# A language-model stack on one core: the feed-forward's down products two chunks behind, and no expert-sum steps at the mixer's end

## The edit

The three steps of the expert sum at the mixer's end go to the feed-forward, between the splitting of x and the first chunk. The third part of x is made by DVE instead of POOL, and the first chunk multiplies all of part one, then part two, then part three, each as soon as it is there. The down products follow two chunks behind gate and up; those of the last four chunks come after all gate and up products, the last two chunks of them token tile by token tile, and DVE begins its closing sums tile by tile. The buffers of the chunk's parts grow from 2 to 4, those of the product from 2 to 3, and one of a chunk's expert steps stands on DVE between the product and the first subtraction.

```diff
--- before.py
+++ after.py
-MIX_STEPS = MIX_SCAN + NT * (MIX_TOP + len(MIX_GROUPS) + MIX_OUT + MIX_NORM)
+MIX_STEPS = MIX_SCAN + NT * (MIX_TOP + len(MIX_GROUPS)) + (NT - 1) * (MIX_OUT + MIX_NORM)
 FFN = STEPS - MIX_STEPS - DELTA_CONV * QKV_T // 2 - DELTA_Z * 2 * NT - DELTA_LOOP
-FFN_STEPS = [FFN // FF_T + (c < FFN % FF_T) for c in range(FF_T)]
+FFN_FIRST = 3
+FFN_STEPS = [(FFN - FFN_FIRST) // FF_T + (c < (FFN - FFN_FIRST) % FF_T) for c in range(FF_T)]
...
                 square(NT - 1)
                 inverse(NT - 1)
-                beside.act(act, MIX_OUT)
                 spread(NT - 1)
-                beside.act(act, MIX_NORM)
...
-                beside.dve(dve, MIX_OUT)
                 residual(NT - 1)
-                beside.dve(dve, MIX_NORM)
                 normed(NT - 1)
...
                     beside.pool(pool, len(MIX_GROUPS) + (MIX_OUT + MIX_NORM if t >= 1 else 0))
-                beside.pool(pool, MIX_OUT + MIX_NORM)
...
+    LAG, LATE, DEEP = 2, 4, 4
...
-        f = sb("f_f", [P, 2, SEQ], F32, st)
-        fs = [sb(f"f_f{i}", [P, 2, SEQ], BF16, st) for i in range(3)]
+        f = sb("f_f", [P, 3, SEQ], F32, st)
+        fs = [sb(f"f_f{i}", [P, DEEP, SEQ], BF16, st) for i in range(3)]
...
-                sp.wait_ge(sem("f_d_mm"), FF_T)
+                sp.wait_ge(sem("f_out_mm"), NT)
...
-                pe.wait_ge(sem("f_x"), KT)
-
-                def down(c):
-                    pe.wait_ge(sem("f_f"), c + 1)
-                    if c == 0:
-                        pe.wait_ge(sem("f_down_in"), 16)
-                    for t in range(NT):
-                        for i in range(3):
-                            mm = nc.tensor.matmul(bank[t][:], fs[i][:, c % 2, t * P:(t + 1) * P], w_d[:, c, :],
-                                                  start=(c == 0 and i == 0), stop=(c == FF_T - 1 and i == 2))
-                    mm.then_inc(sem("f_d_mm"), 1)
+
+                def down(c, t):
+                    for i in range(3):
+                        mm = nc.tensor.matmul(bank[t][:], fs[i][:, c % DEEP, t * P:(t + 1) * P], w_d[:, c, :],
+                                              start=(c == 0 and i == 0), stop=(c == FF_T - 1 and i == 2))
+                    return mm
 
                 for c in range(FF_T):
                     if c >= 2:
                         pe.wait_ge(sem("f_prod"), c - 1)
-                    for w, z in ((w_g, 4), (w_u, 5)):
-                        for k in range(KT):
-                            for i in range(3):
-                                mm = nc.tensor.matmul(bank[z + 2 * (c % 2)][:], w[:, k, c * P:(c + 1) * P], xs[i][:, k, :],
-                                                      start=(k == 0 and i == 0), stop=(k == KT - 1 and i == 2))
+                    if c == 0:
+                        for i, ready in enumerate(("f_x0", "f_x1", "f_x")):
+                            pe.wait_ge(sem(ready), KT)
+                            for w, z in ((w_g, 4), (w_u, 5)):
+                                for k in range(KT):
+                                    mm = nc.tensor.matmul(bank[z][:], w[:, k, 0:P], xs[i][:, k, :],
+                                                          start=(k == 0 and i == 0), stop=(k == KT - 1 and i == 2),
+                                                          skip_group_check=True)
+                    else:
+                        for w, z in ((w_g, 4), (w_u, 5)):
+                            for k in range(KT):
+                                for i in range(3):
+                                    mm = nc.tensor.matmul(bank[z + 2 * (c % 2)][:], w[:, k, c * P:(c + 1) * P], xs[i][:, k, :],
+                                                          start=(k == 0 and i == 0), stop=(k == KT - 1 and i == 2))
                     mm.then_inc(sem("f_gu_mm"), 1)
-                    if c >= 1:
-                        down(c - 1)
-                down(FF_T - 1)
+                    if LAG <= c < FF_T - LATE + LAG:
+                        pe.wait_ge(sem("f_f"), c - LAG + 1)
+                        if c == LAG:
+                            pe.wait_ge(sem("f_down_in"), 16)
+                        for t in range(NT):
+                            mm = down(c - LAG, t)
+                        mm.then_inc(sem("f_d_mm"), 1)
+                for c in range(FF_T - LATE, FF_T - 2):
+                    pe.wait_ge(sem("f_f"), c + 1)
+                    for t in range(NT):
+                        down(c, t)
+                for t in range(NT):
+                    for c in (FF_T - 2, FF_T - 1):
+                        if t == 0:
+                            pe.wait_ge(sem("f_f"), c + 1)
+                        mm = down(c, t)
+                    mm.then_inc(sem("f_out_mm"), 1)
...
                 for j in range(KT):
                     act.wait_ge(sem("f_xT_mm"), j + 1)
                     nc.scalar.copy(xs[0][:, j, :], bank[j][:]).then_inc(sem("f_x0"), 1)
...
+                if before:
+                    before.act(act, FFN_FIRST)
 
                 for c in range(FF_T):
                     act.wait_ge(sem("f_gu_mm"), c + 1)
                     if c >= 2:
                         act.wait_ge(sem("f_prod"), c - 1)
                     A(gate[:, c % 2, :], bank[4 + 2 * (c % 2)][:], ACT.Silu, scale=col(m, "gs", c)).then_inc(sem("f_gate"), 1)
-                    first(c)
+                    act.wait_ge(sem("f_prod"), c + 1)
+                    if c >= DEEP:
+                        act.wait_ge(sem("f_d_mm"), c - DEEP + 1)
+                    nc.scalar.copy(fs[0][:, c % DEEP, :], f[:, c % 3, :]).then_inc(sem("f_f0"), 1)
                     if before:
                         before.act(act, FFN_STEPS[c])
...
+
+                def third(j):
+                    dve.wait_ge(sem("f_x1"), j + 1)
+                    V.tensor_tensor(xs[2][:, j, :], rest[:, j, :], xs[1][:, j, :], ALU.subtract).then_inc(sem("f_x"), 1)
+
                 for j in range(KT):
                     dve.wait_ge(sem("f_x0"), j + 1)
                     V.tensor_tensor(rest[:, j, :], bank[j][:], xs[0][:, j, :], ALU.subtract).then_inc(sem("f_xr"), 1)
+                    if j >= 2:
+                        third(j - 2)
+                third(KT - 2)
+                third(KT - 1)
+                if before:
+                    before.dve(dve, FFN_FIRST)
                 for c in range(FF_T):
                     dve.wait_ge(sem("f_gate"), c + 1)
-                    if c >= 2:
-                        dve.wait_ge(sem("f_f"), c - 1)
-                    V.scalar_tensor_tensor(f[:, c % 2, :], bank[5 + 2 * (c % 2)][:], col(m, "us", c), gate[:, c % 2, :],
+                    if c >= 3:
+                        dve.wait_ge(sem("f_f"), c - 2)
+                    V.scalar_tensor_tensor(f[:, c % 3, :], bank[5 + 2 * (c % 2)][:], col(m, "us", c), gate[:, c % 2, :],
                                            ALU.mult, ALU.mult).then_inc(sem("f_prod"), 1)
+                    if before:
+                        before.dve(dve, 1)
                     dve.wait_ge(sem("f_f0"), c + 1)
-                    V.tensor_tensor(f[:, c % 2, :], f[:, c % 2, :], fs[0][:, c % 2, :], ALU.subtract).then_inc(sem("f_fr"), 1)
+                    V.tensor_tensor(f[:, c % 3, :], f[:, c % 3, :], fs[0][:, c % DEEP, :], ALU.subtract).then_inc(sem("f_fr"), 1)
                     if before:
-                        before.dve(dve, FFN_STEPS[c])
-                dve.wait_ge(sem("f_d_mm"), FF_T)
-                for t in range(NT):
+                        before.dve(dve, FFN_STEPS[c] - 1)
+                for t in range(NT):
+                    dve.wait_ge(sem("f_out_mm"), t + 1)
                     chain.step(V.tensor_tensor(tmp[:, t, :], bank[t][:], row(m, "ds"), ALU.mult))
                     chain.step(V.tensor_tensor(tmp[:, t, :], tmp[:, t, :], m.x[:, t, :], ALU.add))
...
                 for j in range(KT):
                     pool.wait_ge(sem("f_xr"), j + 1)
                     g.tensor_copy(xs[1][:, j, :], rest[:, j, :]).then_inc(sem("f_x1"), 1)
-                    pool.wait_ge(sem("f_x1"), j + 1)
-                    g.tensor_tensor(xs[2][:, j, :], rest[:, j, :], xs[1][:, j, :], ALU.subtract).then_inc(sem("f_x"), 1)
+                if before:
+                    before.pool(pool, FFN_FIRST)
                 for c in range(FF_T):
                     pool.wait_ge(sem("f_fr"), c + 1)
-                    if c >= 2:
-                        pool.wait_ge(sem("f_d_mm"), c - 1)
-                    g.tensor_copy(fs[1][:, c % 2, :], f[:, c % 2, :]).then_inc(sem("f_f1"), 1)
+                    if c >= DEEP:
+                        pool.wait_ge(sem("f_d_mm"), c - DEEP + 1)
+                    g.tensor_copy(fs[1][:, c % DEEP, :], f[:, c % 3, :]).then_inc(sem("f_f1"), 1)
                     pool.wait_ge(sem("f_f1"), c + 1)
-                    g.tensor_tensor(fs[2][:, c % 2, :], f[:, c % 2, :], fs[1][:, c % 2, :], ALU.subtract).then_inc(sem("f_f"), 1)
```

(8 more changed lines are left out.)

## The program it belongs to

```python
x = _layernorm(x + _L0_attn_ref(x, ...))     # state-space mixer, 64 heads
x = _layernorm(x + _L0_ffn_ref(x, ...))      # feed-forward, 512 -> 1536 -> 512
x = _layernorm(x + _L1_attn_ref(x, ...))     # delta rule, 16 heads
x = _layernorm(x + _L1_ffn_ref(x, ...))      # product-key experts
...
gate = jax.nn.silu(_quantized_matmul(x, gate_w, gate_scale))
up = _quantized_matmul(x, up_w, up_scale)    # the weights are rounded to fp8
fuse = gate * up
return _quantized_matmul(fuse, down_w, down_scale)
...
de = down_embed[indices]                     # 64 experts for each token
ue = up_embed[indices]
z = jnp.einsum('btd,bthkd->bthk', h, de)
z = act(z * jax.nn.softmax(sc, axis=-1))
out = jnp.einsum('bthk,bthkd->btd', z, ue)
```

## The kernel as it stood

| What | Before |
|---|---|
| median of 3 runs | 4844.99 us |
| the profiled execution, its time | 4833.84 us |
| the profiled execution, its span | 4831.9 us |
| granted TensorE clock, mean of the span | 0.816 |
| PE, matmuls | 3484.6 us busy (72%) |
| DVE | 3008.4 us (62%) |
| POOL | 1552.9 us (32%) |
| ACT | 1267.7 us (26%) |
| L844, down products, 576 matmuls | 150.6 us, idle before them 46.4 us, 46.0 of it until POOL f_f L927 |
| L854, gate products, 576 matmuls | 143.7 us, idle before them 24.8 us until POOL f_x L920 |
| L1894, gathers, 1024 | 1083.9 us, 1058 ns each |

### One profiled run, no edit

How to read it: one execution, slowest core, us unless ns; L and a number is a source line. 1 busy time by engine, 2 the same in 40 slices (tenths; PEclk the granted TensorE clock), 3 DMA queues, 4 the chain that set the end, 5 groups by cost and what they waited for, 6 DMA issues and landing times. The chain is left out here.

```text
span 4831.9 us, 83789 instructions
## 1 busy us (share of the span) xinstructions
PE 3484.6 (72%) x33216; PEld 2455.2 (51%) x33216; DVE 3008.4 (62%) x8162; ACT 1267.7 (26%) x3464; POOL 1552.9 (32%) x1476
## 2 busy tenths in 40 slices
PE   6788889887767787896758878887676878877000
PEld 3444578764433476793433367675343346767000
DVE  4643433256866766536868767636786776644888
ACT  2432322224412322122431232212441232222000
POOL 1111211013454423103437333201445343210776
PEclk9889878888878887798879878888887888879555
DMA  3111000134445333224346413213444532232888
GB/s 130 57 54 70 1 2 2 66 109 143 122 145 185 101 89 86 90 84 159 106 118 221 137 44 106 83 75 126 139 125 151 180 99 87 81 114 82 287 283 265
DMA packets 105887, 555.96 MB, mean 115 GB/s; under 512 B 19600, under 2 KB 19984, under 8 KB 97936
## 3 DMA queue, kind: packets, MB, share of 16 engines
q0 software_dynamic: 81920, 402.72, 27.0%
q1 hardware_dynamic: 20976, 143.08, 7.8%
q10 hardware_dynamic: 2592, 4.72, 0.3%
HBM read 541.54 MB, written 8.91 MB: 114 GB/s over the span
## 5 line engine op out<-in xcount | busy, mean ns | idle before, releaser
L1894 POOL DMA_INDIRECT ring<-experts_dram,idx x1024 | 1083.9, 1058 | 1589.6 <-DVE xr L1957 1245.5
L1957 DVE SCALAR_TENSOR_TENSOR xr<-ring,sum_w,xr 128x512 f32<-128x512 f32 x1024 | 785.0, 767 | 51.7 <-ACT sum_w L1919 43.2
L1929 DVE CUSTOM_DVE_ANT_0 ring<-ring,ht 128x256 f32<-128x256 f32 x1024 | 472.1, 461 | 84.9 <-DMA ring<-experts_dram,idx 80.0
L1152 PE MATMUL bank<-g_work 64*64 64x64 f32 x9728 | 339.2, 227 | 58.9 <-DVE g_work L1491 58.7
L652 ACT ACTIVATE s_pre<-bank,s_ncs 128x128 f32<-128x128 f32 x1024 | 287.9, 373 | 341.0 <-PE bank L505 199.8
L1152 PEld LDWEIGHTS bank<-g_work 64*64 64x64 f32 x9728 | 328.2, 142 | 71.5 <-DVE g_work L1491 69.3
L734 DVE TENSOR_TENSOR s_cv<-s_pre,s_g 128x512 f32<-128x512 f32 x256 | 220.8, 889 | 124.7 <-ACT s_pre L652 124.3
L1289 ACT COPY g_work<-bank 128x512 f32<-128x512 f32 x288 | 154.7, 589 | 467.8 <-PE bank L1152 467.8
L1491 DVE TENSOR_TENSOR g_work<-bank,level 128x512 f32<-128x512 f32 x160 | 102.9, 685 | 224.8 <-PE bank L1152 224.8
L516 PE MATMUL bank<-s_cv,s_xd 128*32 128x128 f32 x2048 | 126.8, 326 | 155.0 <-DVE s_cv L734 154.8
L1152 PE MATMUL bank<-g_work,slotB 64*64 64x64 f32 x5120 | 180.4, 229 | 51.6 <-issue 32.3
(11 more groups left out here) (324 smaller groups left out, 6929.0 us busy)
## 6 DMA issues: line engine op xcount, KB each, us to landing
ring<-experts_dram,idx POOLq DMA_INDIRECT x1024, 4.4
slotA<-w_xbc_dram SPq DMA_DIRECT2D x5, 2560.0 KB, 9.2
slotB<-w_z_dram SPq DMA_DIRECT2D x5, 2048.0 KB, 13.7
slotC<-w_o_dram SPq DMA_DIRECT2D x5, 2048.0 KB, 18.1
slotA<-w_qkv_dram SPq DMA_DIRECT2D x4, 2048.0 KB, 8.8
slotB<-w_qkv_dram SPq DMA_DIRECT2D x4, 2048.0 KB, 14.9
slotC<-w_z_dram SPq DMA_DIRECT2D x4, 2048.0 KB, 11.2
slotA<-w_o_dram SPq DMA_DIRECT2D x4, 2048.0 KB, 9.4
```

Source lines behind the costliest of these rows:

```text
L1152: return T.matmul(o[r, i * 64:(i + 1) * 64], left(r, n, i), right(r, n, i), start=True, stop=True)
L1894: self.nc.gpsimd.indirect_dma_start(out=self.s.rows[:, n % EBUF, i, :], out_offset=None, in_=self.d["experts"], in_offset=bass.IndirectOff ...
L1929: self.nc.vector.tensor_tensor_reduce(out=down, in0=down, in1=self.m.ht[:, t, :], scale=1.0, scalar=0.0, op0=ALU.mult, op1=ALU.add, accum_ ...
L1957: self.nc.vector.scalar_tensor_tensor(x, self.s.rows[:, n % EBUF, i, DP:], self.s.w[:, n % EBUF, i:i + 1], x, ALU.mult, ALU.add).then_inc( ...
```

## On the chip

Run time went down by 1.8%.

| What | Before | After |
|---|---|---|
| median (4 runs each, on the same chip) | 4840.05 us | 4749.72 us (4741.09 to 4753.52) |
| ratio, 95% interval | | 0.9815 [0.9802, 0.9829] |
| span of the profiled execution | 4831.9 us | 4748.3 us |
| granted TensorE clock, mean of the span | 0.816 | 0.827 |

The kernel is 90 us faster; the median before is 4840.05 us, with a fourth run beside the three whose median stands ahead of the prediction. From the page of the kernel after: the busy times of the engines, and the group of the down products (busy us, mean ns of one | idle before them, releaser).

The account below looks back on a forecast made before the run. TensorE was taken to bound the first sequence's stretch, DVE the other three. Gains of 56 us (mixer's end), 31 us (three feed-forwards) and 15 us (first sequence) took 102 us off 4845, giving 4743; predicted 4745 us, range 4718 to 4790.

Parts of the forecast that it names:

- The mixer's end: Between last mixer matmul and feed-forward's transposes: without expert steps TensorE idles 3.7 us, not 22.42; 18.7 us per sequence, 56 us.
- the moved steps fit into DVE's idle time: Feed-forward before the first product: DVE idles 13.57 us, so the steps, about 8 us of DVE, and x's third part fit.
- The start of the three feed-forwards: Taking x part by part starts TensorE about 6 us earlier; about 3.5 us is left in three sequences after the moved steps.
- From the first product to the end of the sums: Feed-forward's chunk loop and closing sums, three sequences: about 3 us off the loop's waits and 4 us off the end.
- the loop's 3 us: Chunk loop: a step between product and subtraction covers part of DVE's 0.68 us wait in 12 chunks, about 3 us.
- the forecast 4 us: Feed-forward's end: DVE's sums began 12 us after the last product; single tiles and fewer steps behind take 4 us off.
- Together, forecast 10.5 us for each of the three: Feed-forward of the three sequences with steps: start, chunk loop and end gain 10.5 us each, 31 us.
- The first sequence, forecast 15 us: Feed-forward without expert steps: 6 us at the start, 5 us of waiting, 4 us of overlap at the end.
- the wait for the last chunk: First sequence's feed-forward: TensorE's waiting for the last chunk falls away, a gain of 5 us.
- The way to the other side: Moved steps hold ACT, DVE, POOL; POOL's gathers limit chunks and block's end; some 5 us more per sequence, about 4862 us; slower 0.03.

## Afterwards

### Why the prediction was right

The main cause is the mixer's end. Three expert steps had stood there in each of three sequences; without them TensorE's idle time before the feed-forward fell from 22.4 to 3.7 us, 56.1 us in all. With the three steps moved alone the kernel took 4785.46 us against 4839.22, which is 54 us of the 90; with the new feed-forward alone 4802.91 us, which is 36 us. The prediction was 4745 us (4718 to 4790), the measured time 4749.72 us. Its steps, one by one:

- **The mixer's end, forecast 56 us: right, and for the reasons given.** The forecast compared the sequences with steps to the first one, which has none. With only POOL's gathers moved out, the idle time fell to 12.3 us and the kernel took 35 us less; with only ACT's order exchanged, so that the steps no longer stood behind its wait for the last matmul, it fell to 16.6 us and the kernel took 20 us less.
- **That the moved steps fit into DVE's idle time (13.57 us before the first product): right.** With the steps moved alone, the feed-forward took 144.4 to 145.4 us, where it had taken 143.9 to 144.8.
- **The start of the three feed-forwards, forecast 3.5 us each: a little more.** In the last one the first product came 14.15 us after the transposes' start, not 18.56, which is 4.4 us.
- **From the first product to the end of the sums, forecast 7 us shorter in each of the three (3 in the chunk loop, 4 behind it): wrong, it stayed as long**, 122.91 us before and 123.08 us after in the last one, and within 0.7 us in the two others. This is the step that failed. DVE, which the forecast saw working there almost without a gap, was busy for 109.5 of the 122.9 us. What the loop's 3 us were to come from did happen: DVE's waits for ACT fell from 8.2 to 4.3 us. But DVE's waits for gathers, at which the forecast put nothing, grew from 3.7 to 9.4 us. The price left out what the new order brings forward. TensorE now ends gate and up products ahead of the last four down products, so the 4 MB of weights for the next block are asked for at 3681 us, 15 us before the twelfth product, and not just before it (3779.70 against 3782.01 us in the kernel before). Gathers that land in 4.3 us then took 11.2 us, and DVE stood 4.08 and 2.82 us. With the loads asked for later the stretch took 117.6 us, 5.3 us less than before the change, though the next block then began 10.2 us after DVE's last operation.
- **Taken apart, the loop became 3.9 us longer** (99.97 to 103.83 us) **and the part behind it 3.7 us shorter** (22.94 to 19.25 us). That the second comes so near to the forecast 4 us is luck. Before the change DVE stood 0.82 and 2.91 us for gathers behind the twelfth product; its waits for gathers now lie ahead of that product. And the order of token tile by token tile had no wait of DVE to remove there: TensorE had ended its last down products at 3792.07 us, 2 us before DVE's first sum. In the chunks with three steps the loop was slower too, 10.35 us from product to product where it had been 10.17 us.
- **The end of the block gained 2.1 us that weren't forecast**, since the next block began 0.33 us after DVE's last operation and not 2.45 us. Before, POOL's first instruction of the next block stood 10.76 us behind its last gather, and now 8.01 us; so POOL's gathers, slow beside the loads, probably held that end too, which no run tried by itself.
- **Together, forecast 10.5 us for each of the three, measured 19.5 us over three, 6.5 us each**; in the last one 4.4 - 3.9 + 3.7 + 2.1 = 6.3 us.
- **The first sequence, forecast 15 us: 12.4 us.** The start gained 6.0 us and the end 3.9 us, as forecast; but the wait for the last chunk, put at 5 us from the last sequence's 5.14 us, was only 2.26 us here.
- **The way to the other side**, a kernel slowed to about 4862 us (5 us for each of three sequences would make it 4860), named POOL's gathers as the limit of each chunk and of the block's end. The first came about in part, with 10.35 us for 10.17 us, and cost far less than the mixer gave; with one of POOL's two parts made by ACT the chunks' distance fell to 10.1 us, and the time to 4742.28 us, too near to 4749.72 to tell apart. The second did not come about in the kernel after, whose block ended 0.33 us behind DVE's last operation; it did with the loads asked for later.

The parts sum to 102 us in the forecast and 88.5 us by the stages (56.6 + 12.4 + 19.5), against which the profiled execution sets 4.7 us of a longer delta rule that runs the same code. That 4745 us lies within 5 us of the measured time is in part luck: the gain was 12 us smaller than the sum, and the forecast counted from 4845 us, where four runs of the kernel before have a median of 4840.05 us.

### What to carry to other kernels

Work that is put into an idle stretch has to have all its engines idle there: DVE was free at the mixer's end, but ACT stood in a wait ahead of its part, and POOL's gathers ran past the block's last instruction. Where the same stage runs once with the filler work and once without, the difference of the two idle times is the price of moving it out, and here it was right to within 1 us. When a new order ends one engine's reads earlier, look for the transfers that this releases, and at whom they then run beside; letting them start later did not help here, since the block's end waited for the gathers beside which they then ran.

### What the runs showed of the hardware

- The end of a block came long after POOL's last gather: 8.36 us in the kernel before and 8.4 us with ACT's order exchanged, with few other transfers, and 17.8 us where weights were loading. In the first case the gathers' rows had landed some 5 us before that end, so the wait is longer than the flight. What POOL does in that time no row names; without gathers at the end the next block followed DVE by 0.32 us.
- Loads of whole weights slow down the gathers beside them: a median of 4.3 us from issue to landing became 11.2 us.
- DVE and POOL slow each other down. While POOL made a part from 3617.99 to 3619.48 us, DVE's dot product took 1.37 us instead of 0.42, and ended 0.27 us behind it:

```profile
3618.38 1.37 DVE L1956 CUSTOM_DVE_ANT_0 ring<-ring,ht 128x256 f32<-128x256 f32 x1
```

The Trainium skill's "SBUF — State Buffer", section "SBUF: two separate sides", says that VectorE and GpSimd share a port pair: when a VectorE operation with two SBUF inputs meets a GpSimd operation that reads SBUF, the one that starts first has the pair for its whole instruction, and the other blocks. The trace fits that: the dot product reads two tiles, began 0.39 us after POOL's part and took 1.37 us against 0.42. POOL's subtraction has a median of 1.475 us in the kernel after, where it was 1.220 us before; how much of that comes from DVE no run shows.
